# One head at a time: batch 0's first query and key stacks moved in 24 transfers instead of six

### What is the reference?

```python
q, k, v = (proj(Wq, bq), proj(Wk, bk), proj(Wv, bv))          # 8 heads of 32
scores = jnp.einsum('bhqd,bhkd->bhqk', q, k) / np.sqrt(D_HEAD)
mask = adj + jnp.eye(n, dtype=adj.dtype)[None] > 0
attn = jax.nn.softmax(jnp.where(mask[:, None], scores, -jnp.inf), axis=-1)
out = jnp.einsum('bhqk,bhkd->bhqd', attn, v)                  # then Wo, + x, layer norm -> h
feat_proj = h @ fc_w.T + fc_b
logits = q(feat_proj) + k(feat_proj).T                        # one number per node each
atten = softmax(leaky(logits + (1 - adj) * -1e9))
y = atten @ feat_proj + h
```

### What was edited?

For batch 0's group 0 alone, `stack` moves one head after the other: for each of the four heads the three parts by two stacks, 24 transfers of 64 KB, each of 32 rows of 2 KB (every fourth row of the source). Each head has a semaphore of its own, `first_stack[i]`. `scores` waits for head i's six transfers ahead of that head's first tile (tiles 0, 2, 4 and 6 of batch 0) in place of one wait ahead of tile 0. `qk_high` of group 0 in batch 1 waits for the four semaphores in place of one. All other stacks are moved as before; the counts of `stacked[0]` are lower by the six transfers that no longer use it.

```diff
+        first_stack = [sem(f"first_stack{i}") for i in range(GH)]
...
+        def stack_count(g, b):
+            return stacked[g].of(f"stack{g}", b) - (6 * 16 if g == 0 and b >= 0 else 0)
...
-                for part, (q_part, k_part) in enumerate(((qt_hi, kt_hi), (qt_lo, kt_hi), (qt_hi, kt_lo))):
+                parts = ((qt_hi, kt_hi), (qt_lo, kt_hi), (qt_hi, kt_lo))
+                if g == 0 and b == 0:
+                    for i in range(GH):
+                        for part, (q_part, k_part) in enumerate(parts):
+                            to = slice(DH * part, DH * (part + 1))
+                            for stack_to, src in ((q_stack, q_part), (k_stack, k_part)):
+                                sp.dma_start(f(stack_to[g][to, i, :]), f(src[g][i:P:GH, :]))\
+                                    .then_inc(first_stack[i], 16)
+                    return
+                for part, (q_part, k_part) in enumerate(parts):
...
-                if s % (TILES // NG) == 0:
-                    pe.wait_ge(stacked[g].sem, stacked[g].of(f"stack{g}", b))
+                if g == 0 and b == 0:
+                    if qt == 0:
+                        pe.wait_ge(first_stack[i], 6 * 16)
+                elif s % (TILES // NG) == 0:
+                    pe.wait_ge(stacked[g].sem, stack_count(g, b))
...
-                act.wait_ge(stacked[g].sem, stacked[g].of(f"stack{g}", b - 1))
+                if g == 0 and b == 1:
+                    for i in range(GH):
+                        act.wait_ge(first_stack[i], 6 * 16)
+                else:
+                    act.wait_ge(stacked[g].sem, stack_count(g, b - 1))
```

### What does the profiler show before the change?

The page is one execution under the profiler, slowest core; times in us unless marked ns, Lnnn a source line. Parts: engine busy times, 40 slices in busy tenths (PEclk is TensorE's granted clock), DMA queues, the critical chain, the costliest instruction groups (busy, mean ns, idle before and its releaser), DMA issues. The chain is left out here.

```text
span 983.4 us, 22056 instructions
## 1 busy us (share of the span) xinstructions
PE 932.2 (95%) x7432; PEld 777.8 (79%) x7432; DVE 768.7 (78%) x2012; ACT 796.1 (81%) x1900; POOL 300.5 (31%) x408
## 2 busy tenths in 40 slices
PE   4498999999999999999999999999999999999966
PEld 3276888888888888888788888878887888888755
DVE  3287987979788797978878797888879797887832
ACT  2187988989888897988889798988989898897923
POOL 0002332334333233433214243432323343232441
PEclk8699999999999999999999999999999999999988
DMA  5576856666575666657476665737666564756100
GB/s 150 85 110 149 118 141 108 130 119 99 136 116 133 108 130 129 109 126 117 123 119 133 123 129 109 118 124 116 150 111 129 108 108 130 118 120 108 44 22 22
DMA packets 74430, 112.59 MB, mean 114 GB/s; under 512 B 6736, under 2 KB 33360, under 8 KB 74320
## 3 DMA queue, kind: packets, MB, share of 16 engines
q1 hardware_dynamic: 74320, 111.18, 58.8%
HBM read 52.44 MB, written 8.39 MB: 62 GB/s over the span
## 5 line engine op out<-in xcount | busy, mean ns | idle before, releaser
L912 DVE CUSTOM_DVE_ANT_0 sm_bank<-sm_bank,masks 128x512 f32<-128x512 f32 x512 | 352.3, 698 | 124.1 <-PE sm_bank L494 121.2
L679 ACT ACTIVATE e<-sm_bank,row_min 128x512 f32<-128x512 f32 x512 | 355.3, 696 | 41.9 <-DVE row_min L912 41.9
L504 PE MATMUL et_bank<-ident,e 128*128 128x128 f32 x2048 | 307.9, 272 | 3.2 <-DVE e_t L920 1.9
L504 PEld LDWEIGHTS et_bank<-ident,e 128*128 128x128 f32 x2048 | 251.6, 140 | 42.5 <-issue 7.3
L494 PE MATMUL sm_bank<-k_stack,q_stack 96*128 96x512 f32 x512 | 248.0, 485 | 13.5 <-DMA k_stack<-kt_lo 12.7
L671 ACT COPY e_t<-et_bank 128x512 f32<-128x512 f32 x272 | 161.0, 592 | 16.1 <-PE et_bank L504 14.2
L920 DVE COPY e_t<-et_bank 128x512 f32<-128x512 f32 x240 | 164.4, 685 | 11.8 <-PE et_bank L504 10.2
L494 PEld LDWEIGHTS sm_bank<-k_stack,q_stack 96*128 96x128 f32 x512 | 97.2, 190 | 43.5 <-issue 25.5
L443 PE MATMUL o_bank<-e_t,v 128*32 128x256 f32 x2048 | 123.8, 382 | 0.0
L476 PE MATMUL shared<-feat,z 128*128 128x256 f32 x512 | 121.6, 381 | 0.8 <-ACT z L621 0.8
L679 ACT ACTIVATION_READ_ACCUMULATOR e<-sm_bank,row_min 128x1 f32 x512 | 106.9, 209 | 0.0
(11 more groups left out here) (110 smaller groups left out, 1578.9 us busy)
## 6 DMA issues: line engine op xcount, KB each, us to landing
adj_in<-in_adj SPq DMA_DIRECT2D x32, 1024.0 KB, 5.3
q_stack<-qt_hi SPq DMA_DIRECT2D x64, 256.0 KB, 7.1
k_stack<-kt_hi SPq DMA_DIRECT2D x64, 256.0 KB, 7.2
x_in<-in_x SPq DMA_DIRECT2D x16, 512.0 KB, 6.4
q_stack<-qt_lo SPq DMA_DIRECT2D x32, 256.0 KB, 7.1
k_stack<-kt_lo SPq DMA_DIRECT2D x32, 256.0 KB, 11.1
h<-in_x SPq DMA_DIRECT2D x16, 512.0 KB, 3.9
out_y<-h SPq DMA_DIRECT2D x32, 256.0 KB, 6.8
```

The costliest lines, as they stand in the source:

```text
L504: last = nc.tensor.transpose(et_bank[n % TURNED][:, c * P:(c + 1) * P], e[:, n % ROOM, c * P:(c + 1) * P], ident[:, :])
L679: nc.scalar.activation(e[:, k, :], sm_bank[n % SCORED][:, :], ACT.Exp, scale=-1.0, bias=row_min[:, k:k + 1], accum_out=row_sum[:, g, qt, i ...
L912: nc.vector.tensor_tensor_reduce(bank[:, :], bank[:, :], mask[b % 2][:, qt * N:(qt + 1) * N], 1.0, -LOWEST, ALU.add, ALU.min, row_min[:, k ...
```

### How long did it take before?

| what | value |
|---|---|
| median of the runs | 985.23 us (985.12 to 985.61) |
| the profiled execution | 985.61 us, of which the span of instructions is 983.4 |
| instructions | 22056 |
| mean granted TensorE clock | 0.981 |
| HBM read, written | 52.44 MB, 8.39 MB |
| SyncE's DMA queue, packets' share of 16 engines | 58.8% |

### Did it help?

Change in run time: -0.44%.

The changed kernel takes 981.05 us (median of five runs, 980.09 to 981.93) against 985.23 us before (five runs, 984.86 to 986.05). The ratio is 0.9956 with a 95% interval of 0.9942 to 0.9971, so 2.9 to 5.7 us were gained. The forecast was 979.5 us, a gain of 5.7, with a range of 978.0 to 984.0.

What follows compares the result with a forecast made beforehand. TensorE was taken as the bound, waiting 12.7 us for batch 0's whole first stack. Tile 6 earlier by 5.46 plus 0.25 at ScalarE gave 5.7 us: 985.61 to 979.9, median 0.4 lower, 979.5; range 978.0 to 984.0.

Steps and rivals of the forecast that it cites:

- What bounded the start, and that tile 6 sets the gain: Batch 0's first scores wait 12.7 us for all six stack transfers; running tile 6 earlier gains 5.46 us.
- The only long gap of TensorE behind a transfer: TensorE's 12.7 us wait at batch 0's first score matmuls, claimed to be its only long wait for a transfer.
- The pace p: Step between SyncE's 24 back-to-back issues of small transfers, taken as 0.55 us from the setup's row broadcasts.
- A small transfer's 2.78 us to landing: Each 64 KB transfer lands 2.78 us after its issue starts: 2.28 fixed plus 0.505 moving.
- ScalarE's catching up, 0.25: After tile 6, ScalarE, having caught up in the gaps, gives up to 0.7 us or nothing; 0.25 taken.
- Stack 1 hidden by half a microsecond: Batch 0's stack 1 lands at 60 to 61 us, before tile 16 wants it at 61.5.
- The clock at tile 6: TensorE's clock should be up from 0.50 by tile 6, at 46.45 us; if not, 1.4 us lost.
- The floor "no earlier than 45.4 us, as all bytes still move at the same rate": Stack 0's last transfer cannot land before 45.4 us, which bounds the issue step from below at 0.505 us.
- the forecast's case: Issue step from 0.505 to 0.60 us, a gain of 6.76 to 4.58 us, 978.5 to 980.7; chance 0.52.
- today's issue step: Rival: SyncE issues the small transfers 0.66 us apart, tile 6 comes 2.95 us earlier, 982.0 us; chance 0.22.
- Slower: Rival: small transfers dear in themselves, deciding from a step of 0.79 us; 989.8 us at 0.99; chance 0.13.
- gained and lost again: Rival: tile 16 waits for stack 1, still landing at 67.2 us, losing all the gain: 985.2 us; chance 0.10.

Runs made afterwards that it cites:

- the last experiment: The 24 small transfers issued part by part, SyncE moving heads 0 and 1, ScalarE heads 2 and 3, against the changed kernel: 979.39 us, single run.

### Why was the prediction right or wrong?

The direction, the mechanism and the range held; two terms of the sum, one step behind it and a bound did not.

- *What bounded the start, and that tile 6 sets the gain:* shown. With one wait the 24 transfers cost 2.9 us; with a wait per head they gain 3.6 to 4.2.
- *"The only long gap of TensorE behind a transfer":* not so over the whole program. In the setup of the kernel before TensorE waits 8.4 us for the load of `kw_col`. That wait lies ahead of the change and is still there after it (8.2 us), so the sum does not suffer.
- *The pace p, taken as 0.55:* mis-sized; it is 0.636. The argument that the plain shape would be issued like the row broadcasts of the earlier trace rows failed: SyncE's step is that of the old stack issues but for 0.02 us. The row nearest by kind, a transfer between the same tiles, was the better one.
- *A small transfer's 2.78 us to landing:* mis-sized the other way; it is 2.1. I took a quarter of a large transfer's moving time, and small ones move faster. Together: head 3 complete at 16.7 us from the first issue, forecast 15.43, of which the pace is 23 x 0.086 = 2.0 too late and the landing 0.7 too early. This is the 1.3 us by which tile 6 missed, -4.13 for -5.46.
- *ScalarE's catching up, 0.25:* 0.20 at the last projection ahead of tile 16.
- *Stack 1 hidden by half a microsecond:* wrong in both profiles. It was issued 15.9 us behind the first stack issue for the 14.5 forecast, as tile 4 came later, and it landed 16.6 and 16.1 us after its own first issue, where I had 14.55 and up to 1 behind `x_in`. With `x_in` early it landed after 14.5, so `x_in` is what delays it. Tile 16 came 0.8 and 0.3 us later than without this. Naming it as the next thing to be late was right; its price was left out of the sum.
- *The clock at tile 6:* as forecast; it rose between 45 and 46 us, and the v projections behind tile 6 ran at full speed.
- *The floor "no earlier than 45.4 us, as all bytes still move at the same rate":* wrong as a bound. With two issuing engines all of stack 0 landed 12.0 us behind the first issue (40.86 + 2.2 - 31.03), not 14.4.
- *The rivals:* the time lies between the forecast's case (978.5 to 980.7) and that of today's issue step (982.0): the step was that rival's, the landing better than both. Slower did not come; the pace of 0.79 us from which it decides was not near. Of gained and lost again, the 0.3 to 0.8 us at tile 16 came. The rule of the Trainium skill ("DMA: Bandwidth & Descriptors", "Rules for kernel authors") to coalesce small transfers agrees with the trace in that the 24 land 2.3 us later in all than the six; but that did not decide the time.

### What carries over to other kernels?

When the first consumer needs a part of what a transfer brings, cut the wait and not only the transfer: price it by when the last part is needed, and count the consumer's work that fits between the arrivals. The small transfers here were paced by their issue, so multiply the issue step of the nearest row of the same kind by their number, and look whether a second engine is idle enough to issue some. Before believing a difference of 1 or 2 us, count both profiles from a common event, and look at the granted clock of every gap.

### What was not expected?

A 256 KB transfer of 128 rows onto 32 x 4 moved at 127 GB/s with a DMA share of 1.07; transfers of 64 KB, with the same bytes in all, moved at 203 GB/s with 0.56 when two engines issued them. Per GB/s the small ones load the DMA engines a third as much (0.28 against 0.84 for 100 GB/s). Every stack of batches 1 to 15 still moves in the slow form, off the critical path.

TensorE's clock makes two steps in the time that come and go between executions of one kernel. In the setup TensorE stands idle ahead of the transposes of `x_in`, for 3.79 us in the profile of before and 3.51 in that of after, and the clock had fallen before them in the one and not in the other. Between 80 and 97 us TensorE waits 1.55 us for VectorE, with small pieces of work around the wait. There the clock fell to half for 3 to 4 us in five of the ten profiles that were compared by marks, and in the last experiment's as well, always at the same place of the work; it cost 1.5 to 1.6 us each time. The profile of before and the first one of the changed kernel have the same wait of 1.55 us and no fall, so the wait alone does not decide it, and what does was not found.

The runs of one kernel spread over some 2 to 4 us. For the kernel before the spread goes with the clock: the six runs of all comparisons that stand at a mean granted clock of 0.983 took 983.6 to 984.8 us, the five at 0.977 took 987.1 to 987.8. For the changed kernel the order is less clear (979.04 us at 0.982, 982.15 at 0.983).
